# Expert tiles of 128 rows in pairs, with every expert's weights kept on chip and copied by a register offset

### What is the reference?

```python
xn = _layernorm(x, axis=-1)
s = _L0_attn_ref(xn, ...)      # gated convolution branch
g = _silu(_L0_ffn_ref(xn, ...))
x = x + s * g

def _L0_ffn_ref(x, ...):       # 16 heads of 8
    x = x + _msa(_layernorm(x, ln1_w, ln1_b), w_qkv, w_proj)
    x = x + _moe_mlp(_layernorm(x, ln2_w, ln2_b), gate_w, gate_b, w1, w2)
    return x

def _moe_mlp(x, gate_w, gate_b, w1, w2):
    logits = xf @ gate_w + gate_b
    one_hot = jax.nn.one_hot(jnp.argmax(logits, axis=-1), E, dtype=xf.dtype)
    h = jax.nn.gelu(jnp.einsum('td,edh->teh', xf, w1), approximate=True)
    y = jnp.einsum('teh,ehd->ted', h, w2)
    out = jnp.einsum('te,ted->td', one_hot, y)
```

### What was edited?

Tiles have 128 rows, and two of them, each with its own expert, are worked as a pair: 40 tiles in 20 pairs, 10 pairs of them in the first group. All experts' weights (8 x 1024 columns of f32) are loaded once, as the last frame begins, into a tensor that shares its place with buffers of the frames. For each half of a pair VectorE copies the first layer's 512 columns and ScalarE the second layer's 512 columns out of it, at an offset that each reads into a register. The first layer's products are over 128 columns instead of 256, and the rows of a pair come with two loads.

```diff
-TILE = 2 * P
-N_TILES = (NB * L + NE * (TILE - 1)) // TILE
+TILE = P
+PAIR = 2 * TILE
+N_TILES = 2 * -(-((NB * L + NE * (TILE - 1)) // TILE) // 2)
+N_PAIRS = N_TILES // 2
+W_COLS = 2 * HID
 N_EDGES = NB * L // TILE
-N_FIRST = -(-((NB - 1) * L - NE * (TILE - 1)) // TILE)
+N_FIRST = -(-((NB - 1) * L - NE * (TILE - 1)) // TILE) // 2 * 2
+FIRST_PAIRS = N_FIRST // 2
...
-        x_tok = sb("x_tok", [P, NT, D])
+        w_all = sb("w_all", [P, NE * W_COLS])
+        w_used = 0
+        def lent(*shape):
+            nonlocal w_used
+            size = int(np.prod(shape))
+            got = w_all[:, w_used:w_used + size]
+            w_used += size
+            return got.rearrange("p (a b) -> p a b", a=shape[0]) if len(shape) == 2 else got
+        x_tok = lent(NT, D)
...
-        wt = [carve([2 * HID]) for _ in range(BUFS)]
-        rt = [carve([2, ROW]) for _ in range(BUFS - 1)]
-        spare = qk_hl[:].rearrange("p q n -> p (q n)").bitcast(F32)
-        rt.append(spare[:, 0:2 * ROW].rearrange("p (h r) -> p h r", h=2))
+        rt = [carve([2, ROW]) for _ in range(BUFS)]
+        w1_now = [carve([2, HID]) for _ in range(2)]
...
+        w2_now = [carve([2, HID]) for _ in range(3)]
...
                 def frame(f):
+                    if f == NB - 1:
+                        load_weights()
...
+                def load_weights():
+
+                    sp.wait_ge(S["e_done"], N_ST * (NB - 1))
+                    sp.wait_ge(S["qk_spilled"], 16 * (NB - 1))
+                    sp.wait_ge(S["xn_part"], NB)
+                    sp.wait_ge(S["x1T_done"], NB)
+                    sp.wait_ge(S["v_done"], NB - 1)
+                    sp.wait_ge(S["sums_done"], NB)
+                    sp.wait_ge(S["hm_ready"], NC * NB)
+                    sp.wait_ge(S["sT_done"], NB - 1)
+                    sp.wait_ge(S["statT_done"], NB)
+                    sp.wait_ge(S["rbc_done"], NB)
+                    sp.wait_ge(S["x2_ready"], NB - 2)
+                    for e in range(NE):
+                        sp.dma_start(w_all[:, e * W_COLS:(e + 1) * W_COLS], w_exp[e]).then_inc(w_loaded, 16)
...
-                def load_tile(i):
-                    r = i % BUFS
-                    row_at = sp.value_load(tile_row[0:1, i:i + 1], min_val=0, max_val=NE * SEG)
-                    exp_at = sp.value_load(tile_exp[0:1, i:i + 1], min_val=0, max_val=NE - 1)
+                def load_pair(i):
                     if i >= BUFS:
                         sp.wait_ge(S["oo_ready"], i - BUFS + 1)
-                    sp.dma_start(rt[r], rows_dram[bass.ds(row_at, TILE), :].rearrange("(h p) r -> p h r", p=P))\
-                        .then_inc(rt_loaded[r], 16)
-                    if i >= BUFS:
-                        sp.wait_ge(S["ye_done"], i - BUFS + 1)
-                    sp.dma_start(wt[r], w_exp[exp_at]).then_inc(wt_loaded[r], 16)
+                    for h in range(2):
+                        row_at = sp.value_load(tile_row[0:1, 2 * i + h:2 * i + h + 1], min_val=0, max_val=NE * SEG)
+                        sp.dma_start(rt[i % BUFS][:, h, :], rows_dram[bass.ds(row_at, TILE), :])\
+                            .then_inc(rt_loaded[i % BUFS], 16)
...
                 def e_hidden(i):
-                    pe.wait_ge(wt_loaded[i % BUFS], loads_of(i))
+                    pe.wait_ge(S["w1_ready"], i + 1)
                     pe.wait_ge(S["x3s_ready"], i + 1)
                     for k in range(NHC):
                         if k % 2 == 0 and i > 0:
                             pe.wait_ge(S["hid_ready"], 2 * i + k // 2 - 1)
-                        last = mm(ps[:, 4 + k // 2, (k % 2) * TILE:(k % 2 + 1) * TILE],
-                                  wt[i % BUFS][:, k * P:(k + 1) * P], x3s[i % 2], start=True, stop=True,
-                                  skip_group_check=True)
+                        for h in range(2):
+                            at = (k % 2) * PAIR + h * P
+                            last = mm(ps[:, 4 + k // 2, at:at + P], w1_now[i % 2][:, h, k * P:(k + 1) * P],
+                                      x3s[i % 2][:, h * P:(h + 1) * P], start=True, stop=True, skip_group_check=True)
                         if k % 2:
                             last.then_inc(S["hid_done"], 1)
...
                 def e_second(i):
+                    pe.wait_ge(S["w2_ready"], i + 1)
                     if i >= 2:
                         pe.wait_ge(S["fe_ready"], i - 1)
                     for h in range(2):
@@ -980,7 +1007,7 @@
                             if h == 0 and k % 2 == 0:
                                 pe.wait_ge(S["hid_ready"], 2 * i + k // 2 + 1)
                             last = mm(ps[:, 6 + i % 2, h * D:(h + 1) * D], hT[i % 2][:, k, h * P:(h + 1) * P],
-                                      wt[i % BUFS][:, HID + k * D:HID + (k + 1) * D], start=(k == 0),
+                                      w2_now[i % 3][:, h, k * D:(k + 1) * D], start=(k == 0),
                                       stop=(k == NHC - 1), skip_group_check=True)
                     last.then_inc(S["ye_done"], 1)
...
-                for i in range(4, N_FIRST):
+                for i in range(4, N_PAIRS):
                     e_hidden(i)
-                    if i + 1 < N_FIRST:
+                    if i + 1 < N_PAIRS:
                         e_transpose(i + 1)
                     e_second(i - 1)
-                e_second(N_FIRST - 1)
-                e_transpose(N_FIRST)
-                for i in range(N_FIRST, N_TILES):
-                    e_hidden(i)
-                    if i + 1 < N_TILES:
-                        e_transpose(i + 1)
-                    if i > N_FIRST:
-                        e_second(i - 1)
-                e_second(N_TILES - 1)
+                e_second(N_PAIRS - 1)
...
+                def second_layer(i):
+
+                    if i == 0:
+                        act.wait_ge(w_loaded, 16 * NE)
+                        act.wait_ge(S["first_tiles"], 2)
+                    if i == FIRST_PAIRS:
+                        act.wait_ge(S["tiles_ready"], 3)
+                    if i >= 3:
+                        act.wait_ge(S["ye_done"], i - 2)
+                    for h in range(2):
+                        w_at = act.value_load(tile_exp[0:1, 2 * i + h:2 * i + h + 1], min_val=0,
+                                              max_val=(NE - 1) * W_COLS)
+                        ins = A(w2_now[i % 3][:, h, :], w_all[:, bass.ds(w_at + HID, HID)], ACT.Copy)
+                    ins.then_inc(S["w2_ready"], 1)
+
                 x3_scale(0)
-                for i in range(N_FIRST):
+                second_layer(0)
+                for i in range(N_PAIRS):
                     if i == 3:
                         f_x3T(NB - 1)
                     if i >= 2:
                         tanh_half(i - 2)
                     gelu(i)
-                    if i + 1 < N_FIRST:
+                    if i + 1 < N_PAIRS:
                         x3_scale(i + 1)
                     if i == 0:
                         f_yTs(NB - 1)
-                tanh_half(N_FIRST - 2)
-                tanh_half(N_FIRST - 1)
-                x3_scale(N_FIRST)
-                for i in range(N_FIRST, N_TILES):
-                    if i >= N_FIRST + 2:
-                        tanh_half(i - 2)
-                    gelu(i)
-                    if i + 1 < N_TILES:
-                        x3_scale(i + 1)
-                tanh_half(N_TILES - 2)
-                tanh_half(N_TILES - 1)
+                    if i + 1 < N_PAIRS:
+                        second_layer(i + 1)
+                tanh_half(N_PAIRS - 2)
+                tanh_half(N_PAIRS - 1)
...
+                def first_layer(i, ready, count):
+
+                    if i == 0:
+                        dve.wait_ge(w_loaded, 16 * NE)
+                    if ready:
+                        dve.wait_ge(S[ready], count)
+                    if i >= 2:
+                        dve.wait_ge(S["hid_done"], 2 * (i - 1))
+                    for h in range(2):
+                        w_at = dve.value_load(tile_exp[0:1, 2 * i + h:2 * i + h + 1], min_val=0,
+                                              max_val=(NE - 1) * W_COLS)
+                        ins = V.tensor_copy(w1_now[i % 2][:, h, :], w_all[:, bass.ds(w_at, HID)])
+                    ins.then_inc(S["w1_ready"], 1)
...
+                first_layer(0, "first_tiles", 2)
+                first_layer(1, None, 0)
                 y_norm(b, NG - 1)
                 f_stats(b)
                 activate_in(0)
                 f_xn2(b)
+                first_layer(2, None, 0)
                 combine(0)
                 activate_in(1)
+                first_layer(3, None, 0)
                 combine(1)
                 r_first(b)
                 r_place(b)
                 activate_in(2)
+                first_layer(4, None, 0)
                 combine(2)
                 next_tiles()
                 activate_in(3)
+                first_layer(5, None, 0)
                 combine(3)
```

(90 more changed lines are left out.)

### What did one profiled run look like?

The page is one execution under the profiler, slowest core; times in us unless marked ns, Lnnn a source line. Parts: engine busy times, 40 slices in busy tenths (PEclk is TensorE's granted clock), DMA queues, the critical chain, the costliest instruction groups (busy, mean ns, idle before and its releaser), DMA issues.

```text
span 734.9 us, 11986 instructions
## 1 busy us (share of the span) xinstructions
PE 658.7 (90%) x3986; PEld 341.6 (46%) x3986; DVE 514.0 (70%) x1235; ACT 430.1 (59%) x831; POOL 171.9 (23%) x204
## 2 busy tenths in 40 slices
PE   3987999989998999999989999999999999788891
PEld 2443434543354345434433443344335447777771
DVE  5974877888788788879857898668768403634442
ACT  2343567666766676677657667666667674344540
POOL 7200301123013302131213124000400201534443
PEclk9885999999999999999989999799999999999996
DMA  7841100231142212122402241033100044778760
GB/s 208 182 101 29 31 17 2 87 75 46 36 94 60 73 59 68 38 73 74 78 9 74 80 67 60 16 90 56 59 17 2 27 159 148 230 261 261 257 226 2
DMA packets 33422, 64.86 MB, mean 88 GB/s; under 512 B 5693, under 2 KB 13886, under 8 KB 32464
## 3 DMA queue, kind: packets, MB, share of 16 engines
q1 hardware_dynamic: 28032, 48.85, 24.1%
q0 software_dynamic: 5328, 15.24, 6.5%
HBM read 40.97 MB, written 23.49 MB: 88 GB/s over the span
## 4 chain that ended last, share of the span: by engine, by line
PE 50%; DVE 15%; issue 10%; DMA 9%; SPq 7%; ACT 5%; POOL 3%; DVEq 0%; POOLq 0%; ACTq 0%
PE ps L685 13%; PE ps L659 11%; DVE mx L1509 7%; SPq L363 6%; PE ps L540 4%; DMA prob<-rows_dram 4%; ACT prob L1069 3%; PE ps L982 2%; PE ps L611 2%; PE ps L589 2%; PE ps L750 2%; DMA q_st<-crow 2%; PE ps L641 2%; PE ps L523 1%; PE ps L498 1%
## 5 line engine op out<-in xcount | busy, mean ns | idle before, releaser
L1509 DVE TENSOR_REDUCE mx<-ps 128x1 f32<-128x512 f32 x512 | 326.8, 683 | 100.7 <-PE ps L611 98.7
L1069 ACT ACTIVATE prob<-ps 128x512 f32<-128x512 f32 x512 | 277.8, 596 | 193.8 <-PE ps L659 193.5
L659 PE MATMUL ps<-q_st,k_st 26*128 26x512 f32 x512 | 150.6, 508 | 10.5 <-DMA q_st<-crow 7.9
L611 PE MATMUL ps<-k_st,q_st 24*128 24x512 f32 x512 | 141.1, 508 | 4.7 <-DVE mx L1509 3.2
L659 PEld LDWEIGHTS ps<-q_st,k_st 26*128 26x128 f32 x512 | 59.6, 186 | 156.3 <-ACT prob L1069 100.2
L685 PE MATMUL ps<-prob,v_sb 128*32 128x512 f32 x1024 | 129.7, 627 | 1.9 <-DVE zr L1600 1.8
L611 PEld LDWEIGHTS ps<-k_st,q_st 24*128 24x128 f32 x512 | 55.0, 189 | 14.9 <-DVE mx L1509 11.3
L1412 POOL DMA_INDIRECT out_dram<-prob,out_no x46 | 45.3, 985 | 53.8 <-DVE prob L1843 39.3
L540 PE MATMUL ps<-xnT_hl,wc_hl 128*128 128x512 f32 x192 | 55.3, 420 | 2.6 <-DVE u L1567 2.6
L685 PEld LDWEIGHTS ps<-prob,v_sb 128*32 128x32 f32 x1024 | 28.1, 112 | 60.2 <-issue 56.9
L1334 POOL DMA_INDIRECT rows_dram<-row,slot x32 | 32.1, 1005 | 67.2 <-DVE slot L1695 59.9
(11 more groups left out here) (215 smaller groups left out, 816.9 us busy)
## 6 DMA issues: line engine op xcount, KB each, us to landing
prob<-w_exp_dram SPq DMA_DIRECT2D x23, 512.0 KB, 5.3
prob<-rows_dram SPq DMA_DIRECT2D x18, 513.0 KB, 4.4
qk_dram<-qk_hl SPq DMA_DIRECT2D x7, 1024.0 KB, 3.9
q_st<-qk_dram SPq DMA_DIRECT2D x168, 32.0 KB
k_st<-qk_dram SPq DMA_DIRECT2D x168, 32.0 KB
rows_dram<-prob POOLq DMA_DIRECT2D x9, 513.0 KB, 14.3
qk_hl<-rows_dram SPq DMA_DIRECT2D x5, 513.0 KB, 3.9
x_tok<-x_dram SPq DMA_DIRECT2D x8, 256.0 KB, 3.2
```

The source lines that it names most:

```text
L611: mm(ps[:, at % 3, :], q_st[b % 2][rows, g, t * P:(t + 1) * P], k_st[b % 2][rows, g, :], start=True, stop=True).then_inc(S["m_done"], 1)
L659: mm(ps[:, e_bank(b, n), :], k_st[b % 2][rows, g, mt * P:(mt + 1) * P], q_st[b % 2][rows, g, :], start=True, stop=True).then_inc(S["e_done ...
L1069: A(prob[:, (g % 2) * HG + j, mt, :], ps[:, e_bank(b, n), :], ACT.Exp, scale=SCALE).then_inc(S["exp_done"], 1)
L1509: V.tensor_reduce(mx[:, g, t, j:j + 1], ps[:, at % 3, :], AX.X, ALU.max).then_inc(S["max_done"], 1)
```

### How fast was the old version?

| what | value |
|---|---|
| median of the runs | 741.51 us (735.04 to 746.67) |
| profiled execution, its own time | 736.66 us |
| its span | 734.9 us, mean granted clock 0.952 |
| busy in the span | PE 90%, DVE 70%, ACT 59%, POOL 23% |
| 640 to 660 us, of 20.00 | PE 16.62, DVE 7.89, ACT 8.42 busy; DMA share 0.69 |
| 660 to 680 us, of 20.00 | PE 17.30, DVE 8.71, ACT 9.09 busy; DMA share 0.80 |
| 680 to 700 us, of 20.00 | PE 17.88, DVE 9.42, ACT 10.18 busy; DMA share 0.77 |
| rows load, issue to landing, median | 4.4 us (513 KB) |
| weights load, issue to landing, median | 5.3 us (512 KB) |
| end of the last expert product in the chain | 718.03 us |

### What happened to the run time?

New time over old: 1.0471, so slower.

The changed kernel took 774.90 us (median of 4 runs, 770.63 to 777.99) against 742.13 us (4 runs, 735.04 to 746.67): a ratio of 1.0471, 95% interval 1.0366 to 1.0576. Its profiled execution took 772.26 us with a span of 770.5 us, 35.6 us more than before.

What follows compares the result with a forecast made beforehand. Bound by PE and VectorE in one loop, 6.5 us a pair: start near 622, seventeen turns to 732.5, plus 3, 6 and 17 give 759 us against 734.9 profiled, 24 more on the median: 766 us, range 750 to 788.

Steps and rivals of the forecast that it cites:

- this loop: Expert stage: PE's hidden(i+1) waits for a VectorE copy started only after activate_in(i-1), which waits for second(i-1); two copy buffers do not help.
- the wait for one of the four row buffers: Expert stage before: a 4.67 us row load in a loop serving two tiles, 4.7 us a tile; this wait should go.
- The turn of 6.5 us a pair: Expert stage: second layer 1.80, sum and row numbers about 0.8, two copies 1.9, first layer 1.80, transpose pair 0.2 us.
- Each copy at 0.57 us for its register load and 0.4 us for the move: VectorE's first-layer weight copies, expert stage: register load 0.57 us, 512-column move 0.4 us, so 1.9 us for two.
- the way to no loss that was named: VectorE's sequencer loads registers while its datapath works, and copies faster: turn 5.7 us, about 751 us in all; no separate chance.
- ScalarE inside the turn: Expert stage: ScalarE, with its own two copies, needs about 4.4 us and stays inside the 6.5 us turn.
- The weight load as the last frame begins: 4 MB of weights loaded as the last frame begins may delay a row of the queries by a few us.
- the third pair's first layer starts: PE's start of hidden(2) in the expert stage: 618.34 us before, near 622 after, its weights being copied behind f_xn2.
- seventeen even turns: Expert stage: seventeen turns of 6.5 us each, following PE's start of hidden(2) near 622 and reaching 732.5 us.
- what the uneven turns have beyond that: Expert stage: next_tiles and next_places inside the VectorE loop add some 3 us to the seventeen turns.
- from the last first layer to the end of the products: End of the expert stage: the last two layers take 6 us.
- behind the last product: End of the kernel: what follows the last product takes 17 us, as before the change.

### Why was the prediction right?

The main cause of the slower time is an order, not an amount of work: VectorE's copy of the first-layer weights for pair i+2 stood behind its sum for pair i, which waits for the second layer of pair i, and PE's next work behind that second layer is the first layer of pair i+2, which waits for this very copy. PE and VectorE took turns, 6.72 us for each pair, with PE idle for some 2.7 us of it. With the copies put ahead of the sum, and nothing else changed, the kernel took 736.4 us instead of 774.9 us, level with the kernel before (ratio 0.9966, 95% interval 0.9905 to 1.0026). The prediction named this loop and its parts, so it was not right by luck; its size was low: it put the added time at 24 us, and 32.8 us (774.90 - 742.13) were measured.

- **That the wait for one of the four row buffers would go.** Before, it set the pace, with a 4.67 us row load in each turn of two tiles. It went: no DMA is in the chain of the turns, and the DMA engines are busy a third of the time instead of three quarters. It came back once the copies stood ahead of the sum: there the chain is that of the row buffers again, with a 3.16 us load and SyncE's two register loads and two issues in front of it, and a turn is 4.84 us.
- **The turn of 6.5 us a pair, PE and VectorE one after the other.** It was 6.72 us. The part on PE was 4.07 us (forecast 3.8: the first layer took 2.05 us behind a wait, not 1.80), the part on VectorE and the handovers 2.65 us (forecast 2.7).
- **Each copy at 0.57 us for its register load and 0.4 us for the move.** The sum of 1.9 us for two was right: in the turn shown above, 1.94 us pass from the end of the row numbers (701.19) to the end of the second copy (703.13). With the two register loads left out the turn fell by 1.14 us, and the two copies took 0.75 us. The two loads are not alike, though: VectorE stood idle for 0.76 us before the first copy and for 0.31 us before the second. So the way to no loss that was named, registers loaded while the datapath works and a turn of 5.7 us, happened in a small part only: the second load began beside the first copy.
- **ScalarE inside the turn.** Right: with its copies and register loads left out, and one expert's second layer read for every pair, the turn was 6.76 us.
- **The weight load as the last frame begins, said to delay it by a few us perhaps.** The last row maximum of the frames starts at 571.0 us in the kernel before, and at 575.7, 573.6, 571.2 and 577.3 us in the four profiles that have this load (the changed kernel and its three variants, which are alike up to there). One of them has no delay, and the four spread by 6.1 us without a difference in the program up to there, so no cost of the load can be told from this spread, and none is excluded. No run took the load alone out.

The profiled execution came out 12 us above the sum, and the terms show where:

| term | forecast us | measured us |
|---|---|---|
| the third pair's first layer starts | 622 | 625.85 |
| seventeen even turns | 110.5 | 17 x 6.72 = 114.2 |
| what the uneven turns have beyond that | 3 | 124.28 - 114.24 = 10.0 |
| from the last first layer to the end of the products | 6 | 3.9 |
| behind the last product | 17 | 16.5 |
| sum | 758.5, given as 759 | 770.5 |

The start came 3.9 us late because the whole stage did: its first transposes started at 613.00 us, against 608.29 us in the kernel before. From there to the third pair's first layer it took 12.85 us instead of 10.05, so the wait for its copy cost 2.8 us, where the forecast had 3.7.

The term most out of size is the uneven turns. The prediction had 3 us there, for VectorE's placing of the later tiles, and nothing for PE's clock. The runs showed the reverse. Four turns held first layers of 3.21, 3.30, 3.79 and 3.53 us instead of 2.05 (from 625.85, 643.01, 678.79 and 688.22 us; mean granted clock 0.79, 0.79, 0.68 and 0.81). PE's products took 5.70, 5.71, 6.81 and 5.55 us in them instead of 4.07, which is 7.5 us of the 10.0. The turn from 634.11 to 643.01 us had a clock of 1.00 and was 2.2 us too long: the expert choice of the last frame stood in it, with its products on PE and its row places on VectorE. The placing of the later tiles cost nothing that shows: VectorE did the first part of it while it waited for PE (648.79 us, behind a wait of 2.04 us), and the turn with the second part, from 651.33 to 658.04 us, took 6.71 us.

### What carries over to other kernels?

- When a copy or a load is added to feed an engine one step ahead, look at what stands before it in its own engine's instruction order. Two or three buffers give no overlap if the copy is issued behind an instruction that waits for the consumer's latest result; here moving the copies ahead of one sum was worth 38.5 us.
- To find such a loop, add one turn from the chain: if the times of two engines add up to the turn, where overlapped work would let the larger set it (4.07 us of PE and 2.65 us of VectorE with handovers made 6.72 us), they take turns.
- A lower DMA share is no gain by itself: with no weight loads in the expert stage (DMA share 0.49 and less, where it had been 0.69 to 0.80) and the copies well placed, the kernel was level with the one before (ratio 0.9966, interval 0.9905 to 1.0026), since the wait for a row buffer set the pace again.
- A sum of even turns leaves out what a lower clock does to some of them: an engine that now waits in every turn was granted less clock in four of seventeen, 7.5 us in all.

### What did the runs show of the hardware?

- Reading an offset into a register takes several instructions of the engine's queue. On VectorE (changed kernel; durations in ns, least, median and most):

```profile
L1867 DVEq TENSOR_LOAD <-tile_exp x40: 296/303/556, 605.3 to 748.9; - x40
L1867 DVEq FUSED_REGOPS  x40: 190/190/216, 605.9 to 749.3; - x40
```

  On SyncE in the kernel before, the same two took 270 and 152 ns in the median, and two such reads started 0.57 us apart. In VectorE's loop two reads cost 1.14 us a pair. The load itself can run beside the datapath: the second TENSOR_LOAD of the pair shown began at 702.0 us, during the first copy (701.95 to 702.38 us), and left VectorE idle for 0.31 us; the first, behind the row numbers, left it idle for 0.76 us. The Trainium skill, DMA: Bandwidth & Descriptors, section Latency and other measured facts, gives a `tensor_load` floor of about 600 ns. This case does not agree: the load took 303 ns on VectorE and 270 ns on SyncE, and only the whole read comes near that figure.
- VectorE copied 128x512 f32 within on-chip memory in 0.43 us, while its operation on two such sources (tz and zb, into s) took 0.68 us in the kernel before. The Trainium skill, VectorE: DVE Perf Modes, section What auto-detection actually checks, has a single-source operation within SBUF (that memory) in a faster mode that needs one source; the two durations agree with it.
- TensorE's clock fell to its lower level (1.2 of 2.4 GHz) twice in a short stretch of the changed kernel. The granted clock was 0.50 from 679 to 683 us, 1.00 from 685 to 687 us and 0.50 again from 689 to 691 us. The first fall came around a wait of 3.11 us, the second around one of 2.65 us, in a row of waits of 2.6 to 2.8 us that mostly had no such effect. First layers behind waits of 3.38 and 3.62 us were slow as well (3.21 and 3.30 us), and so was one behind only 2.03 us in the kernel with the copies ahead of the sum (3.18 us). But in the run without ScalarE's copies a first layer behind a wait of 3.10 us took 2.05 us. So the wait's length alone does not decide it in these traces, and what does is not shown.
